# U's halves by ScalarE, GpSimd and DMA transposes, its scales behind the first root, a shorter root, and whole logits for batch 0

**Trace summary.** The page is one execution under the profiler, slowest core; times in us unless marked ns, Lnnn a source line. Parts: engine busy times, 40 slices in busy tenths (PEclk is TensorE's granted clock), DMA queues, the critical chain, the costliest instruction groups (busy, mean ns, idle before and its releaser), DMA issues.

```text
span 204.7 us, 2912 instructions
## 1 busy us (share of the span) xinstructions
PE 177.7 (87%) x1062; PEld 104.5 (51%) x1062; DVE 144.3 (71%) x266; ACT 111.4 (54%) x155; POOL 57.3 (28%) x102
## 2 busy tenths in 40 slices
PE   1930447588999999989999999999999999999994
PEld 1300436577976887435884444444444444444443
DVE  1799999799968969889947868990786821006623
ACT  2299789799886642579579278112217701322200
POOL 4478869745400004220054410008041000000000
PEclk9999997999999999999999999999999999999999
DMA  6999999000042202379920058990007894000752
GB/s 218 360 388 390 386 360 161 0 3 0 2 54 51 54 0 39 63 112 194 242 75 0 0 103 172 241 206 0 0 0 94 154 220 152 0 3 18 137 154 102
DMA packets 50132, 25.12 MB, mean 123 GB/s; under 512 B 42821, under 2 KB 43077, under 8 KB 50117
## 3 DMA queue, kind: packets, MB, share of 16 engines
q1 hardware_dynamic: 50112, 24.93, 48.6%
q10 hardware_dynamic: 6, 0.01, 0.0%
HBM read 11.57 MB, written 4.19 MB: 77 GB/s over the span
## 4 chain that ended last, share of the span: by engine, by line
PE 67%; DVE 16%; DMA 7%; ACT 3%; issue 2%; SPq 2%; POOL 1%; DVEq 0%; POOLq 0%
PE prod L1015 17%; PE prod L1019 17%; PE prod L1017 17%; DMA x<-in_x 5%; PE side L1056 4%; PE prod L1045 2%; DMA zT<-z 2%; DVE amax L693 2%; DVE bn L774 2%; DVE bn L685 2%; DVE x L769 2%; PE side L1148 1%; ACT xn L459 1%; DVE cq L760 1%; DVE xq L760 1%
## 5 line engine op out<-in xcount | busy, mean ns | idle before, releaser
L407 POOL TENSOR_TENSOR x<-x,tmask 128x512 f32<-128x512 f32 x16 | 19.9, 1270 | 36.4 <-DVE cq L760 36.4
L1015 PE MATMUL prod<-yT,W_hi 128*128 128x256 f16 (+1 forms) x88 | 27.4, 311 | 0.0
L1017 PE MATMUL prod<-yT,W_hi 128*128 128x256 f16 (+1 forms) x88 | 27.4, 311 | 0.0
L1019 PE MATMUL prod<-yT,W_lo 128*128 128x256 f16 (+1 forms) x88 | 27.4, 311 | 0.0
L1015 PE MATMUL prod<-UT_hi,zT 128*128 128x512 f16 (+1 forms) x64 | 23.8, 372 | 0.6 <-DMA zT<-z 0.6
L1017 PE MATMUL prod<-UT_lo,zT 128*128 128x512 f16 (+1 forms) x64 | 23.8, 372 | 0.0
L1019 PE MATMUL prod<-UT_hi,zT 128*128 128x512 f16 (+1 forms) x64 | 23.8, 372 | 0.0
L1019 PE MATMUL prod<-VT_hi,yT 128*128 128x512 f16 x56 | 21.2, 379 | 0.0
L1015 PE MATMUL prod<-VT_hi,yT 128*128 128x512 f16 x56 | 21.2, 379 | 0.0
L1017 PE MATMUL prod<-VT_lo,yT 128*128 128x512 f16 x56 | 21.2, 379 | 0.0
L535 ACT ACTIVATE hT<-prod,b,wdown 128x512 f32<-128x512 f32 x8 | 6.2, 778 | 26.4 <-PE prod L1019 26.4
(11 more groups left out here) (163 smaller groups left out, 386.2 us busy)
## 6 DMA issues: line engine op xcount, KB each, us to landing
out<-x SPq DMA_DIRECT2D x15, 256.0 KB, 2.4
x<-in_x SPq DMA_DIRECT2D x6, 512.0 KB, 6.9
cx<-in_ctx SPq DMA_DIRECT2D x3, 1024.0 KB, 14.2
cx<-in_ctx SPq DMA_DIRECT2D x2, 512.0 KB, 8.5
hT<-in_L_ffn_W SPq DMA_DIRECT2D x1, 1024.0 KB, 12.0
x<-in_x SPq DMA_DIRECT2D x1, 1024.0 KB, 13.8
yT<-in_L_ffn_V SPq DMA_DIRECT2D x1, 1024.0 KB, 13.9
zT<-in_L_ffn_U SPq DMA_DIRECT2D x4, 256.0 KB, 9.3
```

Of the source, the lines that this page charges most:

```text
L407: g.tensor_tensor(xt, xt, tmask[:, b, :], ALU.add).then_inc(mask_added, 1)
L1015: mm(dst, a_hi(c), m_hi(c), start=(c == 0), stop=False)
L1017: mm(dst, a_hi(c), m_lo(c), start=False, stop=False)
L1019: last = mm(dst, a_lo(c), m_hi(c), start=False, stop=(c == 3))
```

**Starting point.**

| what | value |
|---|---|
| time, median of 3 (lowest to highest) | 208.19 us (208.09 to 208.55) |
| the profiled execution's own time, and its span | 206.51 us, 204.7 us |
| PE / PE weight load | 177.7 us (87%) / 104.5 us (51%) |
| DVE / ACT / POOL | 144.3 (71%) / 111.4 (54%) / 57.3 (28%) |
| chain that ended last, by engine | PE 67%, DVE 16%, DMA 7%, ACT 3%, issue 2% |
| granted TensorE clock, mean | 0.992 |

**Task.**

```python
def quant(x):                       # both operands of the attention product
    scale = 448.0 / jnp.maximum(jnp.max(jnp.abs(x)), 1e-12)
    return jnp.clip(x * scale, -448.0, 448.0).astype(jnp.float8_e4m3fn).astype(jnp.float32) / scale

x = x + tanh(g_xattn[0]) * (einsum('bmk,bkn->bmn', quant(layernorm(x)), quant(ctx)) + mask)
y = layernorm(x)
h = relu(einsum('bsd,de->bse', y, W1) + b1)
alpha = softmax(einsum('bse,ek->bsk', h, W2) + b2)      # K = 8
vx = einsum('krd,bsd->bskr', V, y)                       # R = 64
x = x + tanh(g_ffn[0]) * einsum('bsk,bskd->bsd', alpha, einsum('kdr,bskr->bskd', U, vx))
```

**Patch.**

- U is no longer turned in float32 by TensorE. ScalarE rounds the untransposed U to f16 (`U_hi`, into the buffer z16) and scales the float32 U in place (`U_scaled`, by chunks), GpSimd subtracts (`u_lo_ready`), and four DMA transposes bring both halves to UT. In the place of TensorE's U work stand 90 small products (`keep_warm`).
- The spread of U's sums on TensorE goes behind the first attention products, and `weight_scales(2, 1)` on VectorE behind the root of the first pair.
- The spread of ctx's maxima stands before the last block of V's correction, not behind it.
- The root of batch 0 takes one step of third order and one of Newton's in place of three of Newton's: seven linked operations in place of nine.
- Batch 0's logits and softmax come for all four tiles at once, by `logit_groups` as in the other batches, and VectorE's order of `add_attn(1, ...)`, softmax and `weigh` changes with it.

```diff
@@ VectorE
-                for step in range(3):
-                    link(v.tensor_tensor(newt[:, here], guess[:, here], guess[:, here], ALU.mult))
-                    join()
-                    link(v.scalar_tensor_tensor(newt[:, here], newt[:, here], -0.5, ve[:, B, here], ALU.mult, ALU.mult))
-                    join()
-                    dst = rstd[:, B, here] if step == 2 else guess[:, here]
-                    link(v.scalar_tensor_tensor(dst, newt[:, here], 1.5, guess[:, here], ALU.add, ALU.mult))
-                    join()
+                link(v.tensor_tensor(newt[:, here], guess[:, here], guess[:, here], ALU.mult))
+                join()
+                link(v.tensor_tensor(newt[:, here], newt[:, here], ve[:, B, here], ALU.mult))
+                join()
+                link(v.scalar_tensor_tensor(newt[:, here], newt[:, here], -10.0 / 3.0, newt[:, here], ALU.add, ALU.mult))
+                join()
+                link(v.scalar_tensor_tensor(guess[:, here], newt[:, here], 5.0, guess[:, here], ALU.add, ALU.mult))
+                join()
+                link(v.tensor_tensor(newt[:, here], guess[:, here], guess[:, here], ALU.mult))
+                join()
+                link(v.scalar_tensor_tensor(newt[:, here], newt[:, here], -27.0 / 1024.0, ve[:, B, here],
+                                            ALU.mult, ALU.mult))
+                join()
+                link(v.scalar_tensor_tensor(rstd[:, B, here], newt[:, here], 0.5625, guess[:, here], ALU.add, ALU.mult))
+                join()
...
             to_grid(0, 1, 1)
-            weight_scales(2, 1)
             add_attn(0, 0)
             add_attn(0, 1)
             attn_moments(0, 0)
             attn_moments(0, 1)
             link(gather_moments(0, (0, 1)))
             pair_norms(0)
+            weight_scales(2, 1)
             shift(0, 0, 1)
...
             to_grid(1, 1, 1)
-            softmax_down(0, 0, (0, 1))
-            softmax_up(0, 0, (0, 1))
+            add_attn(1, 0)
+            softmax_down(0)
+            add_attn(1, 1)
+            softmax_up(0)
             weigh(0, 0)
             weigh(0, 1)
-            add_attn(1, 0)
-            add_attn(1, 1)
             add_attn(1, 2)
             attn_moments(1, 0)
             add_attn(1, 3)
-            softmax_down(0, 1, (2, 3))
             attn_moments(1, 1)
-            softmax_up(0, 1, (2, 3))
             attn_moments(1, 2)
             attn_moments(1, 3)
             weigh(0, 2)
@@ ScalarE
+            def U_hi():
+                act.wait_ge(wscale_ready, 2)
+                nc.scalar.activation(z16[:, :, 0:C, :].rearrange("p c e q -> p c (e q)"), U_raw, ACT.Copy,
+                                     scale=wup[:, 2:3]).then_inc(u_hi_ready, 1)
+
+            def U_scaled(chunks):
+                act.wait_ge(u_hi_ready, 1)
+                for c in chunks:
+                    nc.scalar.activation(U_raw[:, c, :], U_raw[:, c, :], ACT.Copy, scale=wup[:, 2:3])\
+                      .then_inc(u_scaled, 1)
...
             scale_half(0, 0, 1)
-            act.wait_ge(wscale_ready, 2)
             act.wait_ge(w_summed, C)
-            for e in range(E):
-                hi_chunk(2, ut_turned, UT_hi, ut_hi_ready, e)
-            lo_chunk(ut_rest, UT_lo, ut_lo_ready, 0)
             magic_x1(0)
             norm_pair(0)
             hi_pair(0)
-            for e in range(1, E):
-                lo_chunk(ut_rest, UT_lo, ut_lo_ready, e)
+            U_hi()
             act.wait_ge(small_loaded, 3 * 16)
             act.wait_ge(w1_lo_ready, 1)
             relu_half(0, 0, 0)
+            U_scaled((0, 1))
             relu_half(0, 0, 1)
             magic_x1(1)
+            U_scaled((2, 3))
...
-            exp_low(0, 0, slice(0, 2))
+            take_lparts(0)
+            exp_low(0)
             hi_z(0, 0)
             hi_z(0, 1)
-            exp_low(0, 1, slice(2, 4))
@@ GpSimd
+            for c in range(C):
+                pool.wait_ge(u_scaled, c + 1)
+                g.tensor_tensor(lo_of(z16, c), U_raw[:, c, :], hi_of(z16, c), ALU.subtract).then_inc(u_lo_ready, 1)
@@ SyncE
+            def turn_U(c):
+                sp.wait_ge(u_hi_ready, 1)
+                sp.wait_ge(u_lo_ready, c + 1)
+                sp.dma_start_transpose(UT[:, :, c * P:(c + 1) * P], both_of(z16, c)).then_inc(ut_landed[c], 16)
+
             turn_xq(0, (1,))
+            for c in range(C):
+                turn_U(c)
             turn_xq(1)
@@ TensorE
-            rest_of_weight(1, V_block, 0, VT_hi, vt_hi_ready, vt_rest)
+            rest_of_V(0)
             pe.wait_ge(amax_ready[0], 1)
             spread(G[0][:, 0:P], amax2[:, 0:1]).then_inc(amax_spread[0], 1)
-            for c in range(1, C):
-                rest_of_weight(1, V_block, c, VT_hi, vt_hi_ready, vt_rest)
+            for c in (1, 2):
+                rest_of_V(c)
             pe.wait_ge(amax_ready[1], 1)
             spread(G[1][:, 0:P], amax2[:, 1:2]).then_inc(amax_spread[1], 1)
-            pe.wait_ge(w_summed, C)
-            for h in range(2):
-                spread(G[2][:, (2 + h) * P:(3 + h) * P], wsum[:, 2 + h:3 + h]).then_inc(wtop_spread, 1)
+            rest_of_V(3)
             turn_xq()
...
-            pe.wait_ge(u_begun, 2 * 16)
-            pe.wait_ge(w_loaded[2], 2 * 16)
-            for e in range(E):
-                pe.wait_ge(vt_lo_ready, e + 1)
-                turn_weight(U_block, e, ut_turned)
-            for e in range(E):
-                rest_of_weight(2, U_block, e, UT_hi, ut_hi_ready, ut_rest)
+            pe.wait_ge(vt_lo_ready, C)
+            pe.wait_ge(w_summed, C)
+            for h in range(2):
+                spread(F[3][:, h * P:(h + 1) * P], wsum[:, 2 + h:3 + h]).then_inc(wtop_spread, 1)
+            keep_warm(G[3], 90)
             turn_y(0)
             turn_y(1)
...
-            small = logits_and_turns()
+            small = turns()
             v_products(0, 0)
             v_products(0, 1, small)
...
-            small = logit_products(0, 5, 1, (2, 3))
+            small = logit_groups(0)
```

More of the change, by code:

```diff
@@ L63, in gated_block @@
         VT_hi, VT_lo = sb("VT_hi", [P, C, KR], F16), sb("VT_lo", [P, C, KR], F16)
-        UT_hi, UT_lo = sb("UT_hi", [P, E, D], F16), sb("UT_lo", [P, E, D], F16)
+        UT = sb("UT", [P, 2 * E, D], F16)
+        UT_hi, UT_lo = UT[:, 0:E], UT[:, E:2 * E]
         xq2 = xq[:, :, :].rearrange("p t d -> p (t d)")
@@ L71, in gated_block @@
         U_raw4 = U_raw.rearrange("p c (k r) -> p c k r", r=R)
-        eye_up = z16[:, 0, :, :].rearrange("p c s -> p (c s)").bitcast(F32).rearrange("p (n q) -> p n q", q=P)
+        eye_up = z16[:, 0, :, :].rearrange("p c s -> p (c s)").bitcast(F32)[:, 0:P]
         tmask = sb("tmask", [P, B, D])
@@ L132, in logit_bank @@
         def logit_bank(b, t):
-            return (G[2] if b == 0 and t < 2 else G[3])[:, t * K:(t + 1) * K]
+            return G[3][:, t * K:(t + 1) * K]
         def turned_xq(t):
@@ L178, in gated_block @@
         vt_turned = sem("vt_turned")
-        ut_turned = sem("ut_turned")
         vt_hi_ready = sem("vt_hi_ready")
-        ut_hi_ready = sem("ut_hi_ready")
+        u_hi_ready = sem("u_hi_ready")
         vt_rest = sem("vt_rest")
-        ut_rest = sem("ut_rest")
+        u_scaled = sem("u_scaled")
         w1_scaled = sem("w1_scaled")
@@ L187, in gated_block @@
         vt_lo_ready = sem("vt_lo_ready")
-        ut_lo_ready = sem("ut_lo_ready")
+        u_lo_ready = sem("u_lo_ready")
+        ut_landed = [sem(f"ut_landed{c}") for c in range(C)]
         moments_ready = sem("moments_ready")
@@ L236, in chunks_before @@
             return 0 if b == 0 else C * (b + 1) if b == 1 else C * (b + 2)
-        def softmaxes(b, p=0):
-            return p + 1 if b == 0 else b + 2
         def xq_turns(b, h):
@@ L314, in turn_z @@
                 if b == 0:
-                    sp.wait_ge(ut_rest, E)
+                    sp.wait_ge(u_lo_ready, C)
                 else:
@@ L417, in _ @@
             pool.wait_ge(wscale_ready, 1)
-            g.tensor_scalar(eye_up[:, 0, :], ident[:, :], wup[:, 1:2], 1.0, ALU.mult, ALU.mult).then_inc(eye_up_ready, 1)
+            g.tensor_scalar(eye_up, ident[:, :], wup[:, 1:2], 1.0, ALU.mult, ALU.mult).then_inc(eye_up_ready, 1)
             add_mask(1, (2, 3))
@@ L429, in _ @@
              .then_inc(undo_a_ready, 1)
-            pool.wait_ge(wscale_ready, 2)
-            g.tensor_scalar(eye_up[:, 1, :], ident[:, :], wup[:, 2:3], 1.0, ALU.mult, ALU.mult).then_inc(eye_up_ready, 1)
             for h in range(2):
@@ L434, in _ @@
                 g.tensor_scalar(half, half, qscale[:, 0:1], 1.0, ALU.mult, ALU.mult).then_inc(x1_scaled, 1)
-            pool.wait_ge(pair_ln_ready, 1)
+            pool.wait_ge(wscale_ready, 2)
             link(g.tensor_tensor(undo_o[:, :], wdown[:, 1:2], wdown[:, 2:3], ALU.mult))
@@ L538, in take_lparts, with exp_low @@
             def take_lparts(b):
-                act.wait_ge(lparts_ready, b)
+                act.wait_ge(lparts_ready, b + 1)
```

(55 more changed lines are left out.)

**After the run.** The kernel now needs 1.6% more time.

The changed kernel takes 211.12 us (median of 4, 210.47 to 211.16), the kernel before beside it 208.14 us: the ratio is 1.0157, with a 95% interval of 1.0128 to 1.0185. That is 3.0 us more, and outside the range of the prediction (207.4 to 210.2 us).

What follows compares the result with a forecast made beforehand. TensorE was taken as the limit from about 56.6 us, VectorE ahead of it. About 1.0 us later at the third tile's z, less 0.2 overlap, gave +0.8 us: 209.0 us, range 207.4 to 210.2; slower 0.54.

Steps and rivals of the forecast that it cites:

- The size of TensorE's stall: In batch 1's attention: z delayed 3.4 us against 2.3 to spare, so TensorE stands still about 1.8 us.
- The landing of z: Behind batch 0's weigh: the transfers of z, issued from 79.72 us before, land in about 3.2 us.
- The gains ahead of it: Ahead of batch 0's late logits: earlier hidden layer, second root and lighter v_products bring TensorE to about 1.2 us ahead.
- The spread of ctx's maxima: On VectorE, no longer behind V's last correction block: of a 1.25 us wait, some 0.9 comes back.
- the root's shorter form: In the root: two links of nine go, at about 0.2 each, giving 0.4 us once per pair.
- The last products of the first hidden block: On TensorE, from about 56.6 us: the first hidden layer starts some 0.55 us earlier.
- The lighter `v_products`: On TensorE behind the first hidden layer: with the second root, they bring it to about 1.2 us ahead.
- The logits' round: Batch 0's four wide products, about 1.0 us, and ScalarE's round: first weigh near 80.4 us, from 76.99.
- The U path: U's transposes by TensorE were hidden behind VectorE, so their removal itself gives nothing.

**Why the prediction was wrong.**

The prediction forecast a loss of 0.8 us, through the whole logits of batch 0; the changed kernel lost 3.0 us (211.12 against 208.14 us). The sign and the cause it named hold. With the softmax of batch 0 in halves again, and all else of the change kept, the kernel took 207.38 us beside 207.29 of before (ratio 0.9999); with nothing but the whole logits put into the kernel before, it took 209.7 us (ratio 1.0117). The main cause is thus that batch 0's logits come whole and late: the first `weigh` starts at 82.03 us instead of 76.99, and TensorE stands idle in the products behind it. About half of the loss comes from a second thing that fell on that late z, a transfer of instructions.

- **The size of TensorE's stall, the step that failed.** The forecast was 1.8 us of standing still, for z alone, so that the third tile's products with z would start about 1.0 us behind the 91.19 us of before. They started at 94.98, 3.8 us behind. There were two idles in this stage, 1.69 and 1.74 us. The first is for a PSUM bank: the fourth `v_products` writes F[2], which `add_attn` of batch 1's fourth tile must have read; that one stood at 80.77 us in before and stands at 84.50 after, behind the softmax and two `weigh`. The prediction did not count this wait at all. In a run with the two late `add_attn` ahead of `weigh`, this idle went and the wait for z was 3.06 us, though that z landed in 3.20; the first product with z came at 89.81 us, as in the changed kernel (89.79). So the bank and z are two limits at nearly the same height. That run took 212.81 us (ratio 1.0231), and in its profile 1.6 us came from the granted clock, which was 0.50 for 3 us after the long idle.
- **The landing of z, priced at 3.2 us.** It took 4.99 us, as a transfer of instructions ran through the transposes. With 32 needless small products in TensorE's list, at a place where it waits anyway, that transfer came 7 us earlier, z landed in 3.1 to 3.2 us, the idle for it was gone, and the kernel took 209.18 us beside 210.82 of the unmoved one. So of the 3.3 us that the changed kernel lost on that chip (before: 207.55 us) 1.6 are this collision. The kernel before has the same thing in its trace: its idle of 0.64 us, at the third tile's products with z, belongs to a z that took 4.62 us with a transfer of instructions between 88 and 89 us, where the others took 3.1 to 3.4. The prediction read this idle and used the landing behind it, but not its cause.
- **The gains ahead of it, put at 1.2 us for TensorE.** They did not arrive. The spread of ctx's maxima gave 0.8 us of its 0.9 (wait 0.43 us instead of 1.25), and the root's shorter form 0.4 us per pair. Against that stood a price that was left out: GpSimd's scaling of batch 1's x lost the wait that had held it back, ran beside VectorE's `shift` and `to_grid`, and made the last `to_grid` 1.95 us long instead of 1.22. With that scaling put later the `to_grid` took 1.24 us and the logits came 0.7 us earlier, though the time of that run (ratio 1.0139, 1.0085 to 1.0193) can't be told from the changed kernel's. The last products of the first hidden block, forecast some 0.55 us earlier than their 56.62 us in before, started at 57.37. Of this difference some 0.55 us are not the change's: VectorE's last maximum of ctx began at 35.41 us instead of 34.86, in a stretch at a lower clock. The lighter `v_products` behind it, without the small logit products, brought only 0.5 us (from there to the same products of the second half it is 13.99 us in place of 14.49), because TensorE then waited 0.77 us for VectorE's low half of y.
- **The logits' round.** From the first hidden block's last products to the first `weigh` it took 24.66 us. The forecast had about 24.3 (80.4 less 56.1), so the late `weigh` itself was sized well; it came 1.6 us behind the forecast 80.4 mainly because the gain ahead of it did not arrive.
- **The U path.** It was said to give nothing, since TensorE's transposes of U lay hidden behind VectorE. The run with the softmax in halves and U's new path kept shows no difference from before, so this holds for the path, the moved scales, the moved spread and the shorter root together; their shares were not measured apart. In that run the transfer of instructions fell elsewhere, so that before's idle of 0.64 us is gone and one of 0.52 us came later, for VectorE; differences of this size hide in the sum.

The Trainium skill, "SBUF — State Buffer", section "Who interferes with whom", says that a VectorE instruction with two SBUF inputs contends with a GpSimd instruction that reads SBUF. This case agrees: `shift` and `to_grid` read two tiles of SBUF, GpSimd's two halves took 5.22 us instead of 2.22 beside them, and one `to_grid` took 1.95 us instead of 1.22.

The Trainium skill, "Advanced Engine Details and Errata", section "ISA Cache", gives a cache line of 16 KB, which is 256 instructions, for what a sequencer holds of its list. The transfers seen here are of 0.02 MB, which agrees, and 32 products (with their weight loads 64 instructions) moved them by 7 to 9 us, which fits lines fetched by place in the list.

What stays open: why a landing is delayed by 1.8 us where the transfer of instructions itself took 5.9% of 16 engines in one microsecond, which is 0.94 us of one engine; and how the 1.6 us that the changed kernel still loses with the transfer out of the way divide between the bank, z and the earlier wait of 0.77 us. With the transfer moved the first z had landed at about the time that the products held up by the bank ended, so taking away the wait for the bank alone can be expected to gain little.

**What to carry to other kernels.**

When an operation is put later in an engine's list, look for everyone who waits for it, the buffers it frees as well as its result: here the softmax was watched and the PSUM bank freed by `add_attn` was not. When a wait is taken from an engine off the critical path, look at what its work now runs beside. And when one transfer of a kind takes 5 us where its like take 3.1, look in the DMA view for a transfer of instructions in the same microseconds; some more or fewer instructions in an idle place tell whether it is the cause, and may be the cheapest cure. When work is taken out of TensorE's list, look at what it would wait for at once: here 0.77 us of the time that the small logits had taken turned into a wait for VectorE.

**What the runs showed of the hardware.**

- A transfer of instructions for TensorE, of 0.02 MB, in the middle of DMA transposes made one land in 4.62 us (before), 4.99 us (after) and 5.02 us (after, on another chip) where its like took 3.0 to 3.4 us. Moving it by 64 instructions of TensorE took 1.6 us off the kernel's time. One that came at the very start of a transpose (at 94.25 to 94.50 us, the transpose of y issued at 94.11, in the kernel with the whole logits alone) delayed nothing: 3.1 us.
- GpSimd's tensor_scalar of 128x1024 in float32 took 1.1 us by itself and 2.6 us beside VectorE's operations with two inputs in SBUF, and the last of these took 0.73 us longer.
- After an idle of TensorE of 3.06 us the granted clock was 0.50 (1.2 GHz) from 90 to 93 us, and products came 0.43 us apart instead of 0.22; after idles of 1.7 us in the same stage it stayed at 1.00.
